# Layer normalisation moved to ScalarE, exponentials with a column bias in two of four head units, and a new order of every engine

### Which function is being tuned?

```python
# once, with the norm (x - mean) / sqrt(var + 1e-5) in front of each part
x = x + tanh(g_xattn[0]) * local_attention(norm(x), ctx)     # 16 heads of 16, window of 16 keys, softmax
x = x + tanh(g_ffn[0])   * experts(norm(x))                  # shared + 8 experts, top 2
x = x + tanh(g_xattn[1]) * attention(norm(x), ctx, mask)     # 16 heads, 128 keys, below
x = x + tanh(g_ffn[1])   * int8_product(norm(x))             # x quantised by row, (256, 256) weights
# attention():
scores = einsum('bhqd,bhkd->bhqk', query, key_) / sqrt(16)
scores = scores + rel_bias.transpose(2, 0, 1)[None]
scores = where(mask, scores, -1e9)
attn = softmax(scores, axis=-1)
x = einsum('bhqk,bhkd->bhqd', attn, value)
# experts():
shared = silu(X @ sW1 + sb1) @ sW2 + sb2
activation = sqrt(softplus(einsum('btd,ed->bte', X, routing_W) + expert_bias))
combine = the top 2 of activation, the rest 0
hdn = silu(einsum('nd,edh->enh', Xf, rW1) + rb1[:, None, :])
routed = einsum('ne,end->nd', cf, einsum('enh,ehd->end', hdn, rW2) + rb2[:, None, :])
```

### Which lines change?

- The normalised tile is no longer computed by one GpSimd instruction. GpSimd computes a column shift = -(mean x rstd), and ScalarE computes rstd x x + shift as an Identity activation. This holds for all four norms.
- In the second attention the units 0 and 1 lose the GpSimd subtraction. ScalarE takes their exponential head by head, with the negated maximum as the activation's column bias. Units 2 and 3 are as before.
- Of the quantisation, the scaling with rounding and the last subtraction move from VectorE to ScalarE. The absolute value of the logits goes from VectorE to ScalarE, and the two additions of the softplus from VectorE to GpSimd. The copy of the two largest values becomes a reduction over one element.
- The banks are assigned anew, all engines get a new order, and the pipeline gets one step more (LAG is in the number of steps, B + LAG).

```diff
-LAG = 5
+LAG = 6
...
-        N_T = {A0.norm: bank[3], FN: bank[4], A1.norm: bank[5]}
-        QK0, V0, QK1, V1 = bank[6], bank[7], bank[0], bank[1]
-        S0, T0, AV0 = (bank[2], bank[0], bank[3], bank[0]), (bank[5], bank[3]), bank[7]
-        S1 = (bank[3], bank[6], bank[5], bank[4])
-        T1 = (bank[0], bank[1], bank[0], bank[6])
-        OA, OG = bank[1], bank[7]
-        O_T = (bank[6], bank[4])
-        Y0, Y1 = bank[1], bank[1]
-        LG, GT, YS = bank[4], bank[1], bank[1]
-        HID_ = (bank[1], bank[7], bank[2])
-        YE = (bank[3], bank[6], bank[2], bank[4])
-        QT, QM = bank[6], bank[4]
+        N_T = {A0.norm: bank[2], FN: bank[4], A1.norm: bank[0]}
+        QK0, V0, QK1, V1 = bank[2], bank[3], bank[0], bank[5]
+        S0, T0, AV0 = (bank[3], bank[1], bank[6], bank[7]), (bank[6], bank[0]), bank[5]
+        S1 = (bank[4], bank[5], bank[0], bank[6])
+        T1 = (bank[5], bank[6], bank[3], bank[5])
+        OA, OG = bank[1], bank[2]
+        O_T = (bank[6], bank[5])
+        Y0, Y1 = bank[4], bank[1]
+        LG, GT, YS = bank[3], bank[5], bank[7]
+        HID_ = (bank[1], bank[4], bank[3])
+        YE = (bank[3], bank[4], bank[7], bank[1])
+        QT, QM = bank[1], bank[3]
...
-            def normalise(b, par, N):
-
-                if N is A0.norm:
-                    upto(pool, A0.norm.xt_ready, b - 1)
-                    upto(pool, A0.norm.rstd_ready, b)
-                if N is FN:
-                    upto(pool, FN.rstd_ready, b)
-                if N is A1.norm:
-                    upto(pool, A1.norm.rstd_ready, b)
-                if N is QN:
-                    upto(pool, QN.rstd_ready, b)
+                upto(pool, N.rstd_ready, b)
                 apart(pool)
-                g.tensor_scalar(N.xn[:, :], source(par, N)[:, :], N.mv[:, 0:1], N.rstd[:, 0:1], ALU.subtract,
-                                ALU.mult).then_inc(N.xn_ready, 1)
+                g.tensor_scalar(N.shift[:, :], N.mv[:, 0:1], N.rstd[:, 0:1], -1.0, ALU.mult,
+                                ALU.mult).then_inc(N.shift_ready, 1)
...
             def subtract1(b, par, u):
 
-                upto(pool, A1.nm_ready, b, 4, u + 1)
+                if u == 2:
+                    upto(pool, A1.nm_ready, b, 4, 3)
+                if u == 3:
+                    upto(pool, A1.nm_ready, b, 4)
...
+                g.tensor_scalar(above[:, :], lg[:, :], 0.0, None, ALU.max).then_inc(above_ready, 1)
...
+            def softplus(b, par):
+
+                upto(pool, lln_ready, b)
+                upto(pool, lost_ready, b)
+                upto(pool, above_ready, b)
+                apart(pool)
+                g.tensor_tensor(lmax[:, :], above[:, :], lln[:, :], ALU.add).then_inc(lmax_ready, 1)
+                upto(pool, lost_ready, b)
+                upto(pool, lmax_ready, b)
+                apart(pool)
+                g.tensor_tensor(lsp[:, :], lmax[:, :], lost[:, :], ALU.add).then_inc(lsp_ready, 1)
...
+            def normalise(b, par, N):
...
+                a.activation(N.xn[:, :], source(par, N)[:, :], ACT.Identity, bias=N.shift[:, 0:1],
+                             scale=N.rstd[:, 0:1]).then_inc(N.xn_ready, 1)
...
             def exps1(b, par, u):
 
-                upto(act, A1.sub_done, b, 4, u + 1)
-                a.activation(A1.t[:, u, :, :], A1.t[:, u, :, :], ACT.Exp).then_inc(A1.p_ready, 1)
+                if u == 0:
+                    upto(act, A1.nm_ready, b, 4, 1)
+                if u == 1:
+                    upto(act, A1.nm_ready, b, 4, 2)
+                if u == 2:
+                    upto(act, A1.sub_done, b, 2, 1)
+                if u == 3:
+                    upto(act, A1.sub_done, b, 2)
+                if u in DIRECT:
+                    for j in range(UH):
+                        i = a.activation(A1.t[:, u, j, :], A1.t[:, u, j, :], ACT.Exp,
+                                         bias=A1.nm[:, UH * u + j:UH * u + j + 1])
+                else:
+                    i = a.activation(A1.t[:, u, :, :], A1.t[:, u, :, :], ACT.Exp)
+                i.then_inc(A1.p_ready, 1)
...
+                a.activation(lab[:, :], lg[:, :], ACT.Abs).then_inc(lab_ready, 1)
...
+            def rounded(b, par):
+
+                upto(act, rsc_ready, b)
+                a.activation(qf[:, :], QN.xn[:, :], ACT.Copy, bias=ROUND, scale=rsc[:, 0:1]).then_inc(qf_ready, 1)
+
+            def integers(b, par):
+
+                upto(act, qc_ready, b)
+                a.activation(qb[:, :], qc[:, :], ACT.Copy, bias=-ROUND).then_inc(qb_ready, 1)
...
-                v.tensor_copy(rep8[:, 0:2], mx8[:, 0:2]).then_inc(rep_ready, 1)
+                v.tensor_reduce(rep8[:, 0:2], mx8[:, 0:2, None], AX_X, ALU.max).then_inc(rep_ready, 1)
...
-                freed(pe, b, (h_ready, 0, 3, 1), (A1.v_done, -1, 1, 1), (A1.x_done, -2, 1, 1), (A0.x_done, 0, 1, 1), (A1.oc_done, -2, 1, 1), (A1.pt_done, -2, 4, 2), (acc_ready, -1, 9, 1), (cft_done, -1, 1, 1))
+                freed(pe, b, (A1.ot_done, -2, 1, 1), (A1.t_ready, -1, 4, 2), (A1.v_done, -1, 1, 1), (A1.pt_done, -2, 4, 4), (A0.o_ready, 0, 1, 1), (A1.pt_done, -2, 4, 1), (cft_done, -1, 1, 1))
...
             def pair_out(b, par, j):
 
                 if j == 0:
-                    freed(pe, b, (A0.t_ready, 1, 4, 3), (A1.t_ready, -1, 4, 1), (A0.norm.xt_done, 1, 1, 1), (A0.pt_done, 0, 2, 2), (acc_ready, -1, 9, 3))
-                if j == 1:
-                    freed(pe, b, (qt_done, -2, 1, 1), (A1.t_ready, -1, 4, 2), (A0.k_done, 1, 1, 1), (A0.ot_done, 0, 1, 1), (A1.pt_done, -2, 4, 4), (acc_ready, -1, 9, 5))
-                    upto(pe, h_ready, b, 3, 2)
+                    freed(pe, b, (h_ready, 0, 3, 3), (qy_ready, -3, 1, 1), (lg_ready, 0, 1, 1), (A0.t_ready, 1, 4, 1), (A0.v_done, 1, 1, 1), (A1.pt_done, -2, 4, 3), (acc_ready, -1, 9, 3))
                 if j == 2:
-                    freed(pe, b, (h_ready, 0, 3, 3), (A0.t_ready, 1, 4, 1), (acc_ready, -1, 9, 7))
...
```

The new orders (lines of the diff as added or kept; the removed ones stand in the kernel above). GpSimd:

```diff
...
+                at(s, par, 3, rstd, FN)
+                at(s, par, 3, mask_values)
+                at(s, par, 2, add_bo)
+                at(s, par, 3, rounding)
+                at(s, par, 3, softplus)
+                at(s, par, 3, activation_root)
+                at(s, par, 2, subtract0, 0)
+                at(s, par, 3, bias_mask, 0)
+                at(s, par, 6, final)
+                at(s, par, 2, subtract0, 1)
+                at(s, par, 4, subtract1, 2)
+                at(s, par, 4, subtract1, 3)
                 at(s, par, 0, rstd, A0.norm)
+                at(s, par, 5, rstd, QN)
+                at(s, par, 3, bias_mask, 1)
+                at(s, par, 3, bias_mask, 2)
+                at(s, par, 3, rstd, A1.norm)
+                at(s, par, 3, bias_mask, 3)
```

ScalarE:

```diff
...
+                at(s, par, 5, oc_out)
+                at(s, par, 6, integers)
+                at(s, par, 3, normalise, FN)
+                at(s, par, 4, qk_out1)
+                at(s, par, 3, xt_out, FN)
+                at(s, par, 4, v_out1)
+                at(s, par, 3, softplus_exp)
+                at(s, par, 6, qt_out)
+                at(s, par, 3, softplus_log)
                 silu_table()
+                at(s, par, 3, silus, 0)
+                at(s, par, 1, xt_out, A0.norm)
+                at(s, par, 5, ot_out, A1)
+                at(s, par, 3, silus, 1)
+                at(s, par, 3, cft_out)
+                at(s, par, 3, silus, 2)
                 exp_and_log_table()
+                at(s, par, 4, exps1, 0)
+                at(s, par, 2, exps0, 0)
+                at(s, par, 2, exps0, 1)
+                at(s, par, 4, exps1, 1)
+                at(s, par, 2, pt_out0, 0)
+                at(s, par, 4, exps1, 2)
+                at(s, par, 4, pt_out1, 0)
+                at(s, par, 2, pt_out0, 1)
+                at(s, par, 4, pt_out1, 1)
+                at(s, par, 4, exps1, 3)
+                at(s, par, 4, pt_out1, 2)
+                at(s, par, 0, normalise, A0.norm)
+                at(s, par, 5, normalise, QN)
+                at(s, par, 3, normalise, A1.norm)
+                at(s, par, 2, ot_out, A0)
+                at(s, par, 4, pt_out1, 3)
+                at(s, par, 3, xt_out, A1.norm)
+                at(s, par, 1, qk_out0)
+                at(s, par, 5, rounded)
```

VectorE:

```diff
...
+                at(s, par, 4, add_pair, 3)
+                at(s, par, 4, stats, A1.norm)
+                at(s, par, 3, heads_out0)
+                at(s, par, 6, levels)
+                at(s, par, 3, residual0)
+                at(s, par, 3, stats, FN)
+                if type(s) is int and s == 3:
+                    gated_weights()
+                at(s, par, 2, v_out0)
+                if type(s) is int and s == 2:
+                    rhs_taken()
+                at(s, par, 6, clipped)
+                at(s, par, 5, heads_out1)
+                at(s, par, 2, banded, 0)
+                at(s, par, 2, banded, 1)
+                at(s, par, 2, banded, 2)
+                at(s, par, 3, router)
```

(102 more changed lines are left out.)

188 lines of the change are left out of this document (20 added, 168 removed).

### Where does the old version spend its time?

The page is one execution under the profiler, slowest core; times in us unless marked ns, Lnnn a source line. Parts: engine busy times, 40 slices in busy tenths (PEclk is TensorE's granted clock), DMA queues, the critical chain, the costliest instruction groups (busy, mean ns, idle before and its releaser), DMA issues. The chain is left out here.

```text
span 510.4 us, 14211 instructions
## 1 busy us (share of the span) xinstructions
PE 444.5 (87%) x5240; PEld 383.2 (75%) x5240; DVE 331.5 (65%) x878; ACT 302.2 (59%) x703; POOL 371.5 (73%) x469
## 2 busy tenths in 40 slices
PE   3478899999998989999999989899999999989661
PEld 2257698878787979888887879797888878867440
DVE  2313558685959586876868595968677685958432
ACT  1324457575756666575857565666657575836455
POOL 5116659697987878787978788787879797867432
PEclk9857999999999999999999999999999999999865
DMA  8510101010101010111101010101001000000000
GB/s 280 238 34 16 35 14 37 12 39 18 42 13 49 13 47 3 30 33 27 34 23 37 15 42 10 47 10 40 7 25 32 25 22 19 16 22 3 12 10 10
DMA packets 20411, 18.43 MB, mean 36 GB/s; under 512 B 5513, under 2 KB 19474, under 8 KB 19986
## 3 DMA queue, kind: packets, MB, share of 16 engines
q1 hardware_dynamic: 20370, 17.88, 11.5%
HBM read 12.70 MB, written 2.10 MB: 29 GB/s over the span
## 5 line engine op out<-in xcount | busy, mean ns | idle before, releaser
L472 POOL TENSOR_TENSOR bm<-rel_sb,mask_neg 128x512 f32<-128x512 f32 x64 | 80.3, 1278 | 0.0
L1145 PE MATMUL bank<-w_sb,h 128*128 128x256 f32 x288 | 71.1, 384 | 8.3 <-ACT qT L662 8.3
L486 POOL TENSOR_TENSOR a_t<-a_t,a_nm 128x512 f32<-128x512 f32 x64 | 65.9, 1039 | 16.4 <-DVE a_nm L783 16.3
L1140 PEld LDWEIGHTS bank<-f_xt,w_sb 128*128 128x128 f32 x576 | 67.1, 196 | 8.3 <-ACT a_v L595 8.1
L1140 PE MATMUL bank<-f_xt,w_sb 128*128 128x128 f32 x576 | 70.2, 282 | 2.2 <-ACT a_v L595 2.0
L1145 PEld LDWEIGHTS bank<-w_sb,h 128*128 128x128 f32 x288 | 52.3, 190 | 19.8 <-issue 7.4
L656 ACT ACTIVATE h<-bank,col 128x128 f32<-128x128 f32 x144 | 39.7, 353 | 34.5 <-PE bank L1140 34.5
L878 DVE SCALAR_TENSOR_TENSOR acc<-bank,cf,acc 128x256 f32<-128x256 f32 x112 | 54.1, 483 | 9.2 <-DVE acc L878 1.8
L509 POOL TENSOR_TENSOR act<-lsp,half 128x8 f32<-128x8 f32 x16 | 26.7, 1666 | 25.0 <-DVE lsp L842 25.0
L777 DVE TENSOR_TENSOR a_t<-bank,bm 128x512 f32<-128x512 f32 x64 | 43.4, 680 | 0.4 <-PE bank L1052 0.4
L449 POOL TENSOR_SCALAR a_xn<-x,a_mv,a_rstd 128x256 f32<-128x256 f32 x32 | 39.4, 1232 | 5.3 <-POOL a_rstd L435 3.7
(11 more groups left out here) (132 smaller groups left out, 950.3 us busy)
## 6 DMA issues: line engine op xcount, KB each, us to landing
a_ctx<-in_ctxT_dram SPq DMA_DIRECT2D x32, 128.0 KB, 2.1
a_vb<-a_v SPq DMA_DIRECT2D x96, 25.5 KB, 1.9
w_sb<-in_weights_dram SPq DMA_DIRECT2D x1, 2304.0 KB, 12.4
x<-in_x_dram SPq DMA_DIRECT2D x16, 128.0 KB, 2.1
out_dram<-y SPq DMA_DIRECT2D x16, 128.0 KB, 1.7
w_sb<-in_weights_dram SPq DMA_DIRECT2D x2, 512.0 KB, 6.8
rel_sb<-in_rel_dram SPq DMA_DIRECT2D x1, 1024.0 KB, 13.0
w_sb<-in_weights_dram SPq DMA_DIRECT2D x1, 1024.0 KB, 15.1
```

The source lines that it names most:

```text
L472: g.tensor_tensor(bm[:, UH * u:UH * (u + 1), :], rel_sb[:, UH * u:UH * (u + 1), :], mask_neg[:, None, :].to_broadcast([P, UH, S]), ALU.add ...
L486: g.tensor_tensor(A1.t[:, u, :, :], A1.t[:, u, :, :], A1.nm[:, UH * u:UH * (u + 1), None].to_broadcast([P, UH, S]), ALU.add).then_inc(A1.s ...
L1140: n = t.matmul(o, wslice(off, k, 0, HID, HID), FN.xt[:, k, :], start=(k == 0), stop=(k == KC - 1))
L1145: return t.matmul(home[:, half_ * D:(half_ + 1) * D], h[par][:, e, :], wslice(2 * ATT_W + W1_W, e, 0, D, D), start=first, stop=True)
```

### What were the times without the change?

| what | value |
| --- | --- |
| time, median of 3 runs | 509.53 us (509.31 to 510.56) |
| the profiled execution, its own time | 512.54 us |
| its span | 510.4 us |
| busy: TensorE, weight loads | 444.5 us (87%), 383.2 us (75%) |
| busy: GpSimd | 371.5 us (73%) |
| busy: VectorE | 331.5 us (65%) |
| busy: ScalarE | 302.2 us (59%) |
| instructions | 14,211 |

### What was expected?

The prediction took TensorE to bound the middle of the run and summed 509.5 - 13 (middle waits) - 2 (start) + 6 (deeper pipeline) = 500.5; it predicted 501 us, between 489 and 514.

### Faster or slower?

New time over old: 0.960, so faster.

The kernel after takes 489.46 us (median of 4 runs, 489.29 to 491.92), against 510.04 us for the kernel before beside it. The ratio is 0.960, with an interval of 0.956 to 0.964: 4.0% faster, where 1.7% had been forecast.

What follows compares the result with a forecast made beforehand.

Steps and rivals of the forecast that it cites:

- That TensorE bounds the kernel, and that the gain is in its idle time: Mid-run, TensorE is the bound; what can be won is its idle time, about 1.4 us a batch of 28.
- That the moved arithmetic is worth nothing by itself: GpSimd falls from about 23 to 18 us a batch, ScalarE rises from 18 to 22, both under TensorE's 27: no gain.
- The term of 13 us for the stalls of the middle: Waits for the coefficients (8.7 us) and ScalarE's queue (8.3 us) in every batch: 13 of 17 us go.
- That the coefficients wait for a late VectorE chain: Gate transpose waits 8.7 us in all for coefficients; new order puts work between, root's result passes through shorter VectorE steps.
- The 2 us to be won at the start by a shorter instruction: At the start, TensorE's 11.3 us wait for the normalised tile loses 2 us through a shorter ScalarE step.
- The 6 us for one more thinly filled step: Pipeline fill: 21 steps become 22, and one more thinly filled step costs some 6 us.
- The rival, that ScalarE's fuller queue holds a copy that TensorE waits for: ScalarE's fixed order: 1 us more each batch, old waits stay, with deeper fill about 517 us; chance of slower 0.20.

### Why the prediction missed the size

The forecast was 501 us, the measured time is 489.46 us, against 510.04 us before (ratio 0.960, 0.956 to 0.964). The direction was right, and the time lies at the very edge of the range of 489 to 514; the gain was 4.0% where 1.7% had been forecast.

**The main cause.** TensorE bounds the kernel, and nearly all of its stalls in the middle of the run are gone: a batch takes 25.9 us instead of 27.7 to 27.8, and in a stretch of 100 us TensorE is busy for 99.1 us instead of 94.9. Each batch has one gate transpose, TensorE's transpose of the experts' coefficients, and over the 15 intervals from the first to the last of them that is 25.9 us (411.4 to 385.5 us), less 5.0 us of longer fill and 0.2 us of longer drain. Neither half of the change does it. With all operations back on their old engines the new order (with its banks and depth) takes 532.1 us, of which some 7 us go to TensorE's clock (seven batches in which the granted clock was at half for 3.4 us took about 1 us more than the others). With the operations moved in the old order it takes 533.3 us. Both are slower than the kernel before, and together they are 20.6 us faster than it. In both tests the places of the operations were chosen by hand, so they show that neither half helps as it stands, not that no other placing could.

**That TensorE bounds the kernel, and that the gain is in its idle time: right.** GpSimd's busy time fell from 371.5 to 288.6 us and ScalarE's rose from 302.2 to 367.9, and TensorE's matmuls are as many as before (5240) and as long (a 128x128 float32 matmul takes 0.27 to 0.28 us in both). A part of the gain shows as busy time, since a stall also costs time inside it (below).

**That the moved arithmetic is worth nothing by itself, as GpSimd at 23 us a batch stays under TensorE: wrong, and this is the step that mattered most for the reasoning.** With the normalisation alone put back on GpSimd the new order takes 508.9 us, so 19.4 of the 20.6 us hang on it. GpSimd was then busy for 77 to 78 us of 100, far from full. What counted was how long one tile took to come: the mean of the second attention's norm lay ready while GpSimd, in its fixed order, was in a mask addition for another 1.3 us, and then took 1.24 us for the tile where ScalarE takes 0.60. From mean to tile passed 3.7 us instead of 2.2, TensorE's slack there was 0.3 us, and it stood still for 1.13 us in the batch. With one mask addition moved behind that norm, so that GpSimd was free, this wait fell from 12.0 to 0.6 us over 328 us, and 7.8 of the 19.4 us came back (501.1 us). So GpSimd's fixed order is shown for two fifths of the loss. The rest is in part more waiting for the norms (TensorE's idle time from the first to the last gate transpose was 10.4 us against 5.6) and in part not traced.

**The term of 13 us for the stalls of the middle: half of the true 25.9, and this is the step that made the forecast miss.** The term took two waits of TensorE, that of the gate transpose for the coefficients (8.7 us) and that of the expert products for ScalarE's queue (8.3 us), and left 4 of their 17 us as what might stay. No discount was due: the first wait fell to 1.5 us and the second went, and TensorE's whole idle time between the first and the last gate transpose fell by 16.8 us (22.4 to 5.6). The other 9.1 us, which the sum had at nothing, came out of TensorE's busy time between the same two points (388.99 to 379.84 us). In a batch of the middle it is 0.5 us (26.4 to 25.9), some 7 us in 15 batches, for a stall also costs time that the profile counts as busy: where TensorE waited for the coefficients, 0.81 us were lost between two matmuls and 0.65 were shown as idle. What is left of the 9.1 us is not traced. Part of it may be work that only moved, as TensorE's busy time outside the two points grew from 55.5 to 59.3 us.

**That the coefficients wait for a late VectorE chain: right, but the cause had been passed over.** TensorE's gate transpose waited for a chain of small VectorE instructions, and one of them was slow for a reason that the forecast did not see. The copy of two values took 1.03 us in 14 of 16 batches, as it ran beside a GpSimd subtraction of 1.04 us, and 0.17 us in the first batch, with GpSimd still. As a reduction it takes 0.15 us. This one instruction changed in the kernel before gives 502.9 us (ratio 0.989, 0.984 to 0.993), some 7 us less. That need not be a share of the 20.6 us, for in the kernel after it isn't needed in this way: there the coefficient subtraction is held for 1.12 us beside a mask addition, and TensorE waits for it in 2 batches of 16 only, since the new order puts hidden blocks and projections in front of the gate transpose.

**The 2 us to be won at the start by a shorter instruction: wrong.** TensorE's wait for the first normalised tiles went from 11.3 to 13.4 us. The column from GpSimd is ready at 7.1 us, but two table loads of 1.28 us stand in front of the activation in ScalarE's order, so the first transposes begin at 10.6 us instead of 8.2. It cost little: with the normalisation back on GpSimd they begin at 8.3 us, and the first gate transpose still comes at 55.6 us (56.2 in the kernel after, 51.2 before).

**The 6 us for one more thinly filled step: right in size.** Fill and drain together are 5.2 us longer, the later start among them, where the two terms together had given 4. No run changed the depth by itself, so how much of it the extra step takes is not shown.

**The rival, that ScalarE's fuller queue holds a copy that TensorE waits for: it did not happen here, and it was real.** In the old order with the moved operations TensorE's wait for the v copy grew from 2.0 to 16.8 us, and the time was 533.3 us. In the kernel after that copy doesn't stand in TensorE's waits.

**The column bias**, the part that gives the change half of its name, brings nothing that can be measured: without it the new order takes 490.5 us. It shortens a batch of the middle from 26.5 to 25.9 us, and fill and drain give that back (the drain is 48.0 us with it and 44.1 without, at a mean granted clock of 0.72 and 0.84).

Not settled: how the 23 us between the normalisation put back (508.9 us) and everything put back (532.1 us) divide over the subtractions, the softplus and the quantisation; with the subtractions alone put back nothing was lost.

### What carries over to other kernels?

Where engines of fixed order feed a TensorE that is busy for 95% of the time, don't ask whether the feeding engine is full, but when it comes to the one tile that TensorE wants next, and how much slack that tile has; a lighter engine and a new order can each lose alone and win together. To size such a gain, take TensorE's whole idle time of one batch and add the part of each stall that its busy time hides. Look for tiny VectorE instructions whose duration equals that of a GpSimd instruction beside them, since another form of the same operation may cost nothing.

### What did the runs show of the hardware?

- A VectorE copy from SBUF to SBUF of 128x2 took 1.03 us beside GpSimd's 1.04 us subtraction and 0.17 us alone. A reduction of the same two values took 0.15 us beside the same subtraction. A subtraction of two SBUF operands (128x8) ran until GpSimd was done: 0.17 us alone, 0.46 us when it began in the middle of GpSimd's instruction, 1.12 us when it began 0.17 us after a mask addition of 1.27 us did. The Trainium skill, "SBUF — State Buffer", section "Who interferes with whom", says that VectorE and GpSimd share one pair of ports, that a copy in a two-port mode and an instruction with two SBUF inputs contend for it with a GpSimd instruction that reads SBUF, and that on trn2 a reduction never does. The trace agrees in all three (that this copy ran in such a mode is inferred from its time).
- An activation of 128x256 took 0.60 us with a column as scale and one as bias (the normalisation, from SBUF), 0.55 us with a column scale alone (the scaling before the rounding, from SBUF), and 0.43 us with none (the last subtraction). The first costs nearly as much as an exponential of 128x512 without a column (0.62 us). The Trainium skill, "ScalarE: Activation LUTs", section "What ACT_TABLE_LOAD costs", gives 186 ns plus 0.833 ns an element, and 93 ns for each column operand. By that the three would take an estimated 0.59, 0.49 and 0.40 us; this case's 0.60 agrees, and its 0.55 and 0.43 lie above, so here the measurements decide.
- With the new order and all operations on their old engines the granted clock fell from 2.4 to 1.2 GHz for 3.4 us at a time, seven times between 150 and 420 us. TensorE stood still for about 2.0 us in each batch there, in one piece, and each dip began within 1.0 us of the end of such a standstill; four of the 11 standstills had no dip behind them. A batch with a dip took about 1 us longer than its neighbours. In the kernel after, with no such stalls, the clock stayed at 2.4 GHz from 77 to 452 us, and in the kernel before, with 1.3 us of idle time a batch, from 66 to 475 us. The idle time of a batch alone does not tell: with the operations moved in the old order it was 2.5 us a batch, in pieces of at most 1.15 us, and the clock stayed at 2.4 GHz from 63 to 476 us. One dip of 3.4 us came without any such stall, at 206 us of the kernel with the normalisation on GpSimd and the mask addition moved, where TensorE had been busy for 49.6 of the 50 us from 150 to 200. Its cause is open.
